# Attention with experts on eight cores: the keys 1024 to 2047 turned compactly and spread by transfers through DRAM

**Profile.** One profiled execution on the slowest core, in us unless ns is written; L12 is line 12 of the kernel. 1 busy time (PEld: TensorE's weight loads), 2 busy tenths in 40 slices (PEclk: granted clock), 3 DMA queues, 4 the chain that ended last, 5 costly groups with the idle time before them and its releaser, 6 DMA issues.

```text
span 134.8 us, 4699 instructions; the slowest of 8 cores (129.7 to 134.8 us)
## 1 busy us (share of the span) xinstructions
PE 126.1 (94%) x1724; PEld 102.4 (76%) x1724; DVE 99.9 (74%) x314; ACT 84.3 (63%) x232; POOL 56.0 (42%) x127
## 2 busy tenths in 40 slices
PE   5979999859989999699999999999999999999993
PEld 5868999637667888578887787777888797678782
DVE  5248999957779999699999989787533788544550
ACT  3138999935593975495689485659850367719420
POOL 7345866715763466004514101439940100089100
PEclk9999999995999999999999999999999999999999
DMA  3999991000000000610940570000000000000000
GB/s 108 191 259 327 339 324 49 4 7 5 0 9 5 6 5 5 194 47 5 309 166 5 165 307 0 10 1 7 0 5 0 5 2 5 0 0 7 0 24 19
DMA packets 4614, 9.87 MB, mean 73 GB/s; under 512 B 1776, under 2 KB 2800, under 8 KB 4592
## 3 DMA queue, kind: packets, MB, share of 16 engines
q1 hardware_dynamic: 4592, 9.57, 22.7%
HBM read 9.31 MB, written 0.26 MB: 71 GB/s over the span
## 4 chain that ended last, share of the span: by engine, by line
PE 80%; DMA 9%; DVE 3%; ACT 3%; POOL 2%; issue 1%; POOLq 0%
PE ring L757 54%; PE acc L757 14%; DMA maxima<-mturned 6%; PE ring L812 4%; DMA qbd<-maxima 3%; PE ring L767 2%; PE ring L995 2%; PE ring L952 2%; ACT prob L662 1%; ACT square L635 1%; POOL qbd L566 1%; DVE masked L1105 1%; PE ring L864 1%; POOL preq L558 1%; ACT preq L647 0%
## 5 line engine op out<-in xcount | busy, mean ns | idle before, releaser
L662 ACT ACTIVATE prob<-ring 128x512 f32<-128x512 f32 (+3 forms) x96 | 40.2, 480 | 15.7 <-PE ring L757 13.5
L757 PE MATMUL ring<-qbd,kst 128*128 128x512 f32 (+2 forms) x96 | 30.9, 388 | 3.4 <-DMA qbd<-maxima 3.2
L1108 DVE TENSOR_REDUCE pmax<-ring 128x1 f32<-128x512 f32 x48 | 31.6, 679 | 2.1 <-PE ring L757 1.9
L757 PE MATMUL ring<-kst,qbd 128*128 128x512 f32 (+1 forms) x80 | 26.3, 397 | 0.4 <-POOL qbd L566 0.4
L578 POOL TENSOR_SCALAR_AFFINE_SELECT prob<-prob 128x64 f32<-128x64 f32 x64 | 16.0, 263 | 25.3 <-ACT prob L662 24.0
L757 PEld LDWEIGHTS ring<-qbd,kst 128*128 128x128 f32 x96 | 17.2, 193 | 8.4 <-DMA qbd<-maxima 3.8
L1105 DVE CUSTOM_DVE_ANT_0 masked<-ring,two 128x256 f32<-128x256 f32 (+1 forms) x32 | 17.4, 550 | 2.9 <-PE ring L757 2.8
L757 PEld LDWEIGHTS acc<-prob,vext 128*9 128x9 f32 x768 | 16.0, 92 | 3.9 <-issue 1.9
L757 PE MATMUL acc<-prob,vext 128*9 128x128 f32 (+7 forms) x768 | 18.5, 246 | 0.0
L757 PEld LDWEIGHTS ring<-kst,qbd 128*128 128x128 f32 x80 | 13.9, 190 | 3.0 <-POOL qbd L566 0.6
L532 POOL TENSOR_TENSOR rstd<-veps,mhalf 128x4 f32<-128x4 f32 (+2 forms) x7 | 6.3, 905 | 16.8 <-DVE veps L1053 13.7
(11 more groups left out here) (172 smaller groups left out, 221.1 us busy)
## 6 DMA issues: line engine op xcount, KB each, us to landing
ew<-ew_in SPq DMA_DIRECT2D x9, 768.0 KB, 5.8
xT<-xT_in SPq DMA_DIRECT2D x4, 256.0 KB, 5.8
two<-two_in SPq DMA_DIRECT2D x1, 304.0 KB, 7.4
one<-one_in SPq DMA_DIRECT2D x1, 208.5 KB, 3.4
three<-three_in SPq DMA_DIRECT2D x1, 162.0 KB, 7.5
two<-two_in SPq DMA_DIRECT2D x1, 130.0 KB, 4.8
xq<-xq_in SPq DMA_DIRECT2D x1, 128.0 KB, 3.3
xT<-xT_in SPq DMA_DIRECT2D x1, 128.0 KB, 4.4
```

What stands on the lines that cost most here:

```text
L662: act.activation(prob[:, u % NPROB, :, col0(u):], scores[:, :, col0(u):], ACT.Exp, scale=SCALE).then_inc(read_sem("scores", u), 1)
L757: return nc.tensor.matmul(o, a, b, start=start, stop=stop, skip_group_check=True)
L1108: dve.tensor_reduce(found, bank("max", q)[:, 0:w], AX, ALU.max).then_inc(read_sem("max", q), 1)
```

**Old kernel.**

- time, median of 3 (us): 132.68 (132.52 to 134.97)
- span of the profiled execution, slowest core (us): 134.8
- spans of the eight cores (us): 129.7 to 134.8
- TensorE busy: 126.1 us, 94%
- VectorE, ScalarE, POOL busy: 99.9, 84.3, 56.0 us
- chain of waits by engine: TensorE 80%, DMA 9%, VectorE 3%, ScalarE 3%, POOL 2%
- turned tiles of queries and keys (L812): 64 of keys, 9.4 us of overlapping spans
- ScalarE's copies of turned keys to `kst`: 16 of 0.60 us
- POOL's products of 128x512 into `qbd`: 8 of 1.10 us

**Task.**

```python
def attention(x, W_Q, W_K, W_V, W_O):          # 16 heads of 8, causal
    Q, K, V = (proj(W_Q), proj(W_K), proj(W_V))
    Q = _apply_rope(Q, cos, sin)
    K = _apply_rope(K, cos, sin)
    scores = jnp.einsum('bhsd,bhtd->bhst', Q, K) / jnp.sqrt(jnp.float32(D_K))
    attn = softmax(where(causal, scores, -inf))
    return (attn @ V) @ W_O.T
x = x + attention(_layernorm(x))
x = x + ffn(_layernorm(x))   # 32 experts of width 128, top 4 of a softmax router, and a shared expert of width 512
```

**Change tried.** For chunks 3 and 4 the padded rows are no longer built. ScalarE writes the rounded part (128 x 512) into one half of the buffer and the low part goes into the other; each half is turned once, so a chunk has two groups of four turned tiles, copied to `kc`. SyncE stores both halves to DRAM and loads them from there into `kst`, in twelve loads a chunk: three places (rounded, rounded, low) for each of four heads, 8 partitions with 4 runs of 512 numbers each. POOL first fills the chunk's columns of `kst` with the tail, a constant column. `far_keys(3)` stands between the maxima of phases 2 and 3 on SyncE, `far_keys(4)` between those of phases 3 and 4. The task lists and banks of all engines are new; the core of the diff follows, with the stretch of TensorE's list around the first uses of chunks 3 and 4.

```diff
+FAR = 3
+FAR_AFTER = {3: FAR, 4: FAR + 1}
...
-K:4@0 max:10@3 max:11@4 V:4@1 max:12@6 max:13@2 max:14@3 scores:0@4 max:15@5 scores:1@6 scores:2@1 scores:3@4 max:16@6 scores:4@2 rows:3,0@1
...
-scores:5@3 scores:6@4 scores:7@5 max:17@2 av:0 max:18@6 max:19@1 max:20@3 max:21@4 scores:8@5 max:22@2 scores:9@6 scores:10@0 scores:11@5 scores:12@1
-av:1 scores:13@6 scores:14@0 scores:15@3 max:23@5 rows:3,1@4 out:0@1 rows:3,2@6 max:24@0 max:25@2 max:26@4 max:27@1 max:28@5 av:2 max:29@6 rows:3,3@0
-max:30@4 rows:4,0@2 max:31@1 max:32@3 scores:16@0 scores:17@5 scores:18@6 av:3 max:33@0 scores:19@2 max:34@4 scores:20@1 rows:4,1@5 scores:21@6
-max:35@2 scores:22@0 scores:23@1 max:36@3 max:37@6 scores:24@4 out:1@0 scores:25@1 rows:4,2@2 scores:26@5 max:38@3 max:39@4 av:4 av:5 scores:27@6
-max:40@2 scores:28@3 max:41@5 rows:4,3@0 max:42@6 scores:29@1 max:43@4 max:44@2 scores:30@3 max:45@0 scores:31@5 max:46@1 out:2@6 av:6 av:7 max:47@2
...
+V:3@1 max:12@4 rows:2,3@3 max:13@6 V:4@0 K:4@3 scores:0@4 scores:1@1 rows:3,0@2 rows:3,1@6 max:14@4 max:15@1 scores:2@0 scores:3@5 max:16@3 scores:4@6
+scores:5@4 max:17@2 scores:6@1 scores:7@0 scores:8@4 scores:9@0 scores:10@3 scores:11@1 scores:12@6 scores:13@5 max:18@2 max:19@4 rows:4,0@0
+rows:4,1@3 scores:14@2 scores:15@5 max:20@6 max:21@1 max:22@3 max:23@5 av:0 av:1 max:24@1 out:0@3 max:25@6 av:2 scores:16@5 scores:17@1 max:26@4
+scores:18@2 max:27@6 max:28@5 max:29@4 scores:19@1 max:30@2 av:3 scores:20@5 max:31@1 scores:21@6 scores:22@4 scores:23@5 max:32@2 out:1@6 scores:24@5
+max:33@4 max:34@2 max:35@6 scores:25@3 scores:26@4 max:36@5 scores:27@2 max:37@0 max:38@1 av:4 av:5 scores:28@5 max:39@0 max:40@6 out:2@1 max:41@3
+max:42@4 scores:29@2 max:43@5 scores:30@0 scores:31@2 max:44@6 max:45@0 max:46@2 av:6 av:7 max:47@5 max:48@4 max:49@6 scores:32@1 scores:33@0 out:3@3
...
+        kc = sb("kc", [P, NCH - FAR, 2, CW], F32, prepared)
...
+        def halves(n):
+            return prek[:, n % 2].rearrange("p t h r -> p (t h r)")[:, 0:2 * CW].rearrange("p (k x) -> p k x", k=2)
+        def rows_end(n, g):
+            if n >= FAR:
+                return kc[:, n - FAR, g]
+            return qT[:, g] if n == 0 else kst[:, g, (n - 1) * CW:n * CW]
         def block_diagonal(f):
...
         def low_part(n):
 
             w = TILES[n]
+            if n >= FAR:
+                return halves(n)[:, 1], roped[:, n % 2], halves(n)[:, 0].bitcast(F32)
...
+            def far_keys(n):
+                for k in range(2):
+                    taken(sp, "rows", n, k)
+                    sp.dma_start(compact[n - FAR, k], kc[:, n - FAR, k]).then_inc(s["kc_out"], 16)
+                sp.wait_ge(s["kc_out"], 32 * (n - FAR + 1))
+                sp.wait_ge(s["tail_pool"], n - FAR + 1)
+                for place, k in ((0, 0), (1, 0), (2, 1)):
+                    for h in range(HG):
+                        at = h * ROWS + place * DK
+                        sp.dma_start(kst[at:at + DK, :, (n - 1) * CW:n * CW].bitcast(F32),
+                                     compact[n - FAR, k].rearrange("(g h d) c -> h d g c", g=NG, h=HG)[h]).then_inc(far_in_s[n - FAR], 16)
 
...
             for f, n in enumerate(LOADS):
                 if f:
                     max_to_queries(f - 1)
+                if f in FAR_AFTER:
+                    far_keys(FAR_AFTER[f])
                 for k in range(sum(LOADS[:f]), sum(LOADS[:f]) + n):
                     load_experts(k)
...
             def low(n):
 
-                if n == 3:
-                    written(pool, "rows", 1, NG - 1)
-                    zero(prek[:, 1, 0, :, 3 * DK + 2]).then_inc(s["pad_pool"], 1)
                 pool.wait_ge(s["hi_act"], n + 1)
                 pool.tensor_tensor(*low_part(n), ALU.subtract).then_inc(s["lo_pool"], 1)
+            def tails(n):
+                pool.wait_ge(s["tab_in"], 16)
+                pool.tensor_copy(kst[:, :, (n - 1) * CW:n * CW], part(two, T_TAIL, 1).unsqueeze(2).to_broadcast([P, NG, CW])).then_inc(s["tail_pool"], 1)
...
                 if n >= 3:
                     written(act, "rows", n - 2, NG - 1)
+                if n >= FAR:
+                    act.activation(halves(n)[:, 0], roped[:, n % 2], ACT.Copy).then_inc(s["hi_act"], 1)
+                    return
                 src = roped[:, n % 2, 0:w * P].rearrange("p (th d) -> p th d", d=DK).unsqueeze(2).to_broadcast([P, w * NH, 2, DK])
                 places = pre(n).rearrange("p t h (c d) -> p (t h) c d", d=DK)
...
             def evacuate_rows(n, g):
                 w = TILES[n] * P
                 written(act, "rows", n, g)
-                dst = qT[:, g] if n == 0 else kst[:, g, (n - 1) * CW:n * CW]
-                act.activation(dst, bank("rows", n, g)[:, 0:w], ACT.Copy).then_inc(read_sem("rows", n, g), 1)
+                act.activation(rows_end(n, g), bank("rows", n, g)[:, 0:w], ACT.Copy).then_inc(read_sem("rows", n, g), 1)
 
...
                 pe.wait_ge(s["mem_pool"], 5)
                 if n == 1:
                     pe.wait_ge(s["pad_pool"], 1)
-                if n == 3:
-                    pe.wait_ge(s["pad_pool"], 2)
                 free("rows", n, g)
                 for t in range(TILES[n]):
                     last = nc.tensor.transpose(bank("rows", n, g)[:, t * P:(t + 1) * P],
+                                               halves(n)[:, g, t * P:(t + 1) * P].bitcast(F32) if n >= FAR else
                                                pre(n)[:, t, g * HG:(g + 1) * HG].rearrange("p h r -> p (h r)").bitcast(F32), ident)
                 last.then_inc(s["ring_pe"], 1)
 
...
-                if q == FIRST_USE[c, g]:
+                if q == FIRST_USE[c, g] and c + 1 >= FAR:
+                    pe.wait_ge(far_in_s[c + 1 - FAR], 16 * 3 * HG)
+                elif q == FIRST_USE[c, g]:
                     taken(pe, "rows", c + 1, g)
...
                 if a == 0:
-                    written(dve, "rows", NCH - 1, NG - 1)
+                    written(dve, "rows", NCH - 1, 1)
+                    dve.wait_ge(s["kc_out"], 32 * (NCH - FAR))
...
+    args.append(nc.dram_tensor("compact", (NCH - FAR, 2, P, CW), F32, kind="Internal").ap())
...
+    ends = (p % ROWS // 2 == 3 * DK // 2).astype(np.float32)[:, None]
```

More of the change, by code:

```diff
@@ L50 @@
 H_TRI, H_ONES, H_IOTA, H_PREV, H_NUMBER, H_FULL, THREE_END = offsets(P, P, NE, NE, 1, 3)
-T_KCOS, T_KSIN, T_DIAG, T_MASK, T_IOTA, T_RW, T_RB, TWO_END = offsets(NT * DK, NT * DK, HG, CW, NE, NE, NE)
+T_KCOS, T_KSIN, T_DIAG, T_TAIL, T_MASK, T_IOTA, T_RW, T_RB, TWO_END = offsets(NT * DK, NT * DK, HG, 1, CW, NE, NE, NE)
 QBUF = 3
@@ L127 @@
 PE_ORDER = """
-dev:1@6 center@0 K:0@6 K:1@0 dev:2@1 K:2@6 rows:0,0@2 rows:0,1@3 rows:0,2@1 dev:3@4 rows:0,3@3 K:3@5 rows:1,0@2 rows:1,1@0 rows:1,2@1 rows:1,3@3
-max:0@2 max:1@0 max:2@6 V:1@1 dev:4@2 rows:2,0@0 V:2@3 max:3@6 max:4@4 rows:2,1@0 max:5@1 rows:2,2@6 rows:2,3@2 max:6@0 max:7@4 max:8@1 max:9@6 V:3@5
-K:4@0 max:10@3 max:11@4 V:4@1 max:12@6 max:13@2 max:14@3 scores:0@4 max:15@5 scores:1@6 scores:2@1 scores:3@4 max:16@6 scores:4@2 rows:3,0@1
-scores:5@3 scores:6@4 scores:7@5 max:17@2 av:0 max:18@6 max:19@1 max:20@3 max:21@4 scores:8@5 max:22@2 scores:9@6 scores:10@0 scores:11@5 scores:12@1
@@ L136 @@
[L136 to L147, removed]
@@ L148 @@
-over:1@0 wT:1@3 sdown turned:1,0@6 hT:1,1@3 overw:1@4 part:5@5 gather:1,2@0 hT:1,2@1 turned:1,1@3 hT:1,3@6 down:1,0@2 down:1,1@4 gu:1,4@0 gu:1,5@6
-down:1,2@1 down:1,3@0 combine:0 combine:1 turned:1,2@6 combine:2 hT:1,4@0 hT:1,5@1 combine:3 down:1,4@6 down:1,5@0 combine:4 combine:5
+dev:1@0 center@1 K:0@1 K:1@0 V:1@2 dev:2@1 K:2@3 rows:0,0@0 dev:3@4 dev:4@0 K:3@1 rows:0,1@4 rows:0,2@5 rows:1,0@6 rows:1,1@2 max:0@6 max:1@3 max:2@4
+V:2@5 rows:2,0@0 rows:2,1@2 rows:1,2@4 max:3@0 max:4@3 max:5@6 rows:2,2@1 rows:0,3@5 max:6@0 max:7@4 rows:1,3@3 max:8@6 max:9@0 max:10@5 max:11@2
@@ new lines @@
+max:33@4 max:34@2 max:35@6 scores:25@3 scores:26@4 max:36@5 scores:27@2 max:37@0 max:38@1 av:4 av:5 scores:28@5 max:39@0 max:40@6 out:2@1 max:41@3
+max:42@4 scores:29@2 max:43@5 scores:30@0 scores:31@2 max:44@6 max:45@0 max:46@2 av:6 av:7 max:47@5 max:48@4 max:49@6 scores:32@1 scores:33@0 out:3@3
+scores:34@2 max:50@1 scores:35@5 aT:0@0 max:51@3 scores:36@2 scores:37@4 scores:38@5 scores:39@6 scores:40@0 y:0@1 max:52@2 max:53@4 max:54@3
+scores:41@5 max:55@1 scores:42@6 av:8 av:9 scores:43@4 x2T:0@6 scores:44@2 max:56@5 max:57@3 max:58@6 max:59@1 scores:45@4 max:60@0 scores:46@5
@@ new lines @@
+sgate:0@2 scores:47@5 lg:0@6 scores:48@3 scores:49@4 scores:50@1 max:61@6 max:62@5 scores:51@3 max:63@0 scores:52@4 max:64@6 max:65@1 max:66@5
+scores:53@3 scores:54@0 scores:55@4 av:10 count:0@6 max:67@4 rank:0@1 max:68@0 max:69@3 av:11 av:12 gather:0,0@4 scores:56@0 max:70@6 scores:57@3
+max:71@1 scores:58@5 sup:0@0 scores:59@3 scores:60@4 gu:0,0@6 scores:61@2 scores:62@4 gather:0,1@3 max:72@2 max:73@0 scores:63@5 scores:64@1 max:74@3
```

(66 more changed lines are left out.)

**Predicted.** TensorE was taken to bound the stretch from 16 us on. Chunk 4's 11.5 us shift, less 1.8 us of turns and 2.1 us of waiting, left about 7.5 us net, hence 140 us, range 135 to 146.

**Effect.** New time over old: 1.313, so slower.

The changed kernel takes 175.69 us against 133.14 us for the kernel before on the same chip, a ratio of 1.313 (95% interval 1.299 to 1.327): 42.5 us slower. 140 us was forecast.

A forecast was written before the change was run, and what follows sets the result against it.

The forecast's parts named there:

- Half of the turns of chunks 3 and 4 are saved, 1.8 us: On TensorE: eight groups of four turned tiles become four, at 0.44 us each, giving back 1.8 us.
- A chunk's twelve loads take 5.8 us to issue: On SyncE, between the maxima of two phases: twelve spreading loads at 0.48 us each, 5.8 us per chunk.
- They land 1.5 us after the last issue: End of a chunk's loads: landing 1.5 us, so chunk 3 arrives at about 49 us and TensorE stands some 5 us.
- Chunk 4 follows at once, its stores at about 49.5 us: On SyncE: phase 3 maxima wait until 47.5 us, round trip 2.0 us, then chunk 4's transfers, landing at about 59 us.
- The first use of chunk 4 shifts by 11.5 us; saved turns and a wait for maxima give back 1.8 and 2.1 us: At max:33 on TensorE: start moves from 47.5 to 59 us; turns and the fifth-phase wait reduce this to about 7.5 us net.
- Nothing behind makes the kernel gain or lose, as TensorE is full there: After chunk 4's first use: TensorE is full to 115 us, so the net 7.5 us is not won back.
- The rival: the loads issue in 0.1 us each and the kernel stays at 132 us: On SyncE: chunk 4 lands near 50 us, savings pay the 2.5 to 3 us shift; within 2% had chance 0.10.

**Why the prediction was wrong.**

The direction and the path were right: the keys of chunks 3 and 4 come back behind their first use, and TensorE, whose list is fixed, stands for them. The size was wrong by 35 us: 140 us was forecast, 175.7 us measured.

**The main cause of the 42.5 us** is that TensorE waits twice for the keys that twelve loads bring back from DRAM, 31.1 us together where the kernel before has no such wait. A second cause is the new task lists: put into the kernel before without any transfer of keys, they cost 9.1 us by themselves (142.47 against 133.34 us), although this kernel still has the turns that the change saves. The rest is read from the trace and not isolated: behind each wait the granted clock was near half, and TensorE's 12.65 us of busy time from 56 to 62 us and from 79 to 86 us ran at a mean clock of 0.56; at full clock it could have been up to 5.6 us shorter, an estimate. Against that stand about 1.8 us of saved turns, also an estimate. The sum, 31.1 + 9.1 + 5.6 - 1.8 = 44.0 us, is near the measured 42.5 us.

The steps of the prediction:

- *Half of the turns of chunks 3 and 4 are saved, 1.8 us.* 48 tiles are turned in place of 64, and two groups of four took 1.05 us in the changed kernel. The saving is small either way; no run isolates it.
- *A chunk's twelve loads take 5.8 us to issue.* Right: 5.43 us.
- *They land 1.5 us after the last issue.* This step failed first, and by most. The landing was 9.0 and 9.1 us from the start of the last issue, so TensorE stood 15.0 us for chunk 3 and not 5. The 1.4 and 1.8 us that the prediction had read were of a 16 KB store and a 4 KB load, and it never asked at what rate 768 KB move when each load writes only 8 adjacent partitions. They moved at 66 GB/s. With the same loads writing 8 partitions that lie 4 apart, the landing fell to 2.7 us and the waits from 31.1 to 23.0 us; with three loads of 32 partitions the data came at 307 GB/s, the waits fell to 13.6 us and the kernel to 159.4 us. The Trainium skill, "SBUF — State Buffer", section "Door 1: The DMA port swizzle", says that a transfer's rate depends on how many of 16 ports its partitions reach, four adjacent partitions sharing one; the three rates (66, 93 and 307 GB/s, the second held back by the issue) agree with that order. By that section of the Trainium skill 8 adjacent partitions reach two ports of 32 bytes at 850 MHz, an estimate of 54 GB/s; the trace shows 66 GB/s inside the wait, and the measurement decides. The Trainium skill, "DMA: Bandwidth & Descriptors", section "Why a DMA increments its semaphore by 16 and not by 1", adds that a transfer over 8 partitions is split over 8 engines; the busy share of 0.55 is near that half of the 16. But the loads to partitions 4 apart have the same split and landed in time, so this was not what made them slow.
- *Chunk 4 follows at once, its stores at about 49.5 us.* Its store went out at 61.9 us. The maxima of phase 3 queued behind the slow loads and came back after 8.7 us. The prediction had 2.0 us for that round trip, read off one of 1.4 us, though the eight of the kernel before took 1.4 to 4.1 us. Then ScalarE's copy of chunk 4's first half stood in its list behind exponentials that TensorE could only feed after its wait for chunk 3, and SyncE stood 5.1 us for it. With that one copy moved ahead, the kernel took 169.8 us, 5.9 us less. The prediction read SyncE's list and not ScalarE's: the two stalls came in series.
- *The first use of chunk 4 shifts by 11.5 us; saved turns and a wait for maxima give back 1.8 and 2.1 us.* By the maxima of phase 4, sent at 49.51 us before and at 86.08 us after, the shift was 36.6 us. The 2.1 us were not won back: TensorE still stood 3.1 us for maxima, as against 3.2.
- *Nothing behind makes the kernel gain or lose, as TensorE is full there.* It was, in the old lists. The prediction took the new lists for neutral, a term of nothing without a reason, and they cost 9.1 us, of which 3.1 us had come up by the maxima of phase 4 (49.51 against 52.60 us).
- *The rival: the loads issue in 0.1 us each and the kernel stays at 132 us.* No such thing: 0.45 us each.

Better transfers alone would not have made the change pay. With three loads a chunk, started a phase earlier, and ScalarE's copy moved ahead, no wait for keys remains, and the kernel still takes 150.8 us: 8.8 us of waiting for maxima that share SyncE with the keys, a start that the interleaved rows make about 2 us later, and the cost of the lists. Whether lists made for such transfers, or another engine issuing them, would bring it below the kernel before was not tried. Which of the moved tasks costs the 9.1 us also stays open.

**What to carry to other kernels.**

Price a transfer by the rows it writes as well as by its bytes: 64 KB loads to 8 adjacent partitions ran at 66 GB/s, 256 KB loads to 32 partitions 4 apart at 307, and one load over spread partitions replaced four. In a kernel of fixed lists, follow a late item through every engine's list, not only the issuing one; a copy that stands behind work which itself waits turns two stalls into a series. And try new lists without the change they were made for: here they cost 9.1 us alone.

**What the runs showed of the hardware.**

- Loads of 64 KB from DRAM to SBUF, in runs of 2 KB: 66 GB/s to 8 adjacent partitions at 0.55 of the DMA engines busy; 93 GB/s to 8 partitions 4 apart at 0.32 busy, and there the issue was the limit. Loads of 256 KB to 32 partitions 4 apart: 307 GB/s at 0.96.
- Issuing a load from SyncE took 0.45 us to 8 adjacent partitions and 0.69 us to 8 partitions 4 apart, with the same number of runs; to 32 partitions 4 apart, with four times the runs, it took 0.64 us.
- A 16 KB store queued behind the loads at 66 GB/s came back after 8.7 us (47.62 to 56.28 us), behind those to 8 partitions 4 apart after 2.1 us (53.00 to 55.13 us), behind the three larger ones after 3.5 us (45.62 to 49.12 us). Without such loads it took 1.4 to 4.1 us in the kernel before; what makes it 4.1 us is not known.
- ScalarE's copy of 128x1024 from `roped` to `prek` took 1.05 us with 8 adjacent numbers to a place and 2.06 us with every number 4 apart.
- In TensorE's first wait for keys, without a matmul, the granted clock was at its lower level (0.51 of 2.4 GHz from 44 to 54 us), and it stayed there for most of the work behind each wait: 0.56 from 56 to 62 us and from 79 to 86 us, and 1.00 from 86 to 90 us.
